# First-layer expert weights centred at the end of the graph stage: a graph layer and a mixture of experts on one core

## The diff under test

The folds move from steps 1 and 2 to the ends of steps 16 and 17. TensorE now makes the whole centred weights (a centring matrix instead of the mean alone), two experts at a time, in four PSUM banks that are free by then; ScalarE and VectorE take lead and rest straight from PSUM. VectorE's four sums fall away. The peaks are taken from the weights as loaded, after steps 2 and 3, with a bound that covers the fold; the scale is made after step 4. Rests are made two experts at a time. The bias parts are made behind the table.

```diff
-        RESTS = [(0, 3), (3, 7), (7, 11), (11, 16), (16, 16), (16, 16)]
+        QUARTERS = 4
+        RESTS = 2 * QUARTERS
+        RESTS_AT = {B: (0, 2), B + 1: (2, 4), B + 3: (4, 6), B + 4: (6, 8)}
...
-        fold_banks = [bank_l, bank_r, bank_l, bank_r]
+        fold_banks = [bank_a[0], bank_a[1], bank_p, bank_g]
...
+                made(pool.affine_select(out=centre[:], in_=centre[:], compare_op=ALU.not_equal, fill=1.0 - 1.0 / D, base=0,
+                                        pattern=[[-1, P]], channel_multiplier=1))
...
+            def lead_of_weights(q, layer):
+
+                if layer == 0:
+                    act.wait_ge(folds_made, q + 1)
+                else:
+                    act.wait_ge(dve_c, DVE_SCALE)
+                act.activation(part_of_weights(q, layer, False), whole_weights(q, layer), ACT.Copy,
+                               scale=scale_f[:, layer:layer + 1]).then_inc(act_c, 1)
...
-                if 8 <= i < 12:
-                    lead_of_weights(i - 8)
+                if 8 <= i < 8 + QUARTERS:
+                    lead_of_weights(i - 8, 1)
+                if i in (B + 2, B + 3):
+                    for q in range(QUARTERS // 2 * (i - B - 2), QUARTERS // 2 * (i - B - 1)):
+                        lead_of_weights(q, 0)
...
+                    q, layer = piece % QUARTERS, 1 - piece // QUARTERS
+                    dve.wait_ge(act_c, piece + 1)
+                    made(dve.scalar_tensor_tensor(out=part_of_weights(q, layer, True), in0=whole_weights(q, layer),
+                                                  scalar=scale_f[:, layer:layer + 1], in1=part_of_weights(q, layer, False),
+                                                  op0=ALU.mult, op1=ALU.subtract), False)
...
-            def fold(q):
-                dve.wait_ge(folds_made, q + 1)
-                part = w1f[:, q * E // FOLDS:(q + 1) * E // FOLDS, :].rearrange("p e h -> p (e h)")
-                dve.tensor_tensor(part, part, fold_banks[q][:], ALU.add).then_inc(folds_added, 1)
...
-                              i >= B and rest_of_weights(*RESTS[i - B])),
-                      i == B + 2 and parts_of_bias())
+                              i in RESTS_AT and rest_of_weights(*RESTS_AT[i])))
...
+                if i == 2:
+                    dve.wait_ge(biases_in, 16 * 5)
+                    dve.wait_ge(w1_in, 16)
+                    dve.tensor_reduce(peak3[:, 2:3], b1_in[:], AX_X, ALU.max, apply_absolute_value=True)
+                    dve.tensor_reduce(peak3[:, 0:1], w1f[:].rearrange("p e h -> p (e h)"), AX_X, ALU.max,
+                                      apply_absolute_value=True)
                 if i == 3:
-                    dve.wait_ge(w1_in, 16)
-                    fold(0)
-                    fold(1)
-                if i == 4:
-                    fold(2)
-                    fold(3)
                     dve.wait_ge(w2_in, 16)
...
+            weave(parts_of_bias())
...
-                pe.matmul(fold_banks[q][:], minus_mean[:], w1f[:, es, :].rearrange("p e h -> p (e h)"),
+                pe.matmul(fold_banks[q][:], centre[:], w1f[:, two_experts(q), :].rearrange("p e h -> p (e h)"),
                           start=True, stop=False)
-                pe.matmul(fold_banks[q][:], part_row[:], b1_row[:, es, :].rearrange("p e h -> p (e h)"),
+                pe.matmul(fold_banks[q][:], part_row[:], b1_row[:, two_experts(q), :].rearrange("p e h -> p (e h)"),
                           start=False, stop=True).then_inc(folds_made, 1)
...
-                if i == 1:
-                    pe.wait_ge(biases_in, 16 * 4)
+                if i == B:
+                    pe.wait_ge(biases_in, 16 * 5)
                     pe.wait_ge(w1_in, 16)
+                    pe.wait_ge(adj_t_ready, T * B)
                     fold(0)
                     fold(1)
-                if i == 2:
+                if i == B + 1:
+                    pe.wait_ge(v_ready, 2 * B)
                     fold(2)
                     fold(3)
...
+                if isinstance(g.n, int) and g.n == 0:
+                    pe.wait_ge(bias_steps, 7)
```

More of the change, by code:

```diff
@@ L93, in gnn_moe_kernel @@
         minus_mean = sb("minus_mean", [P, P])
+        centre = sb("centre", [P, P])
         part_row = sb("part_row", [1, P])
         b1_row = sb("b1_row", [1, E, H])
+        b1_in = sb("b1_in", [P, E * H // P])
         b2_in = sb("b2_in", [P, D])
@@ L100, in gnn_moe_kernel @@
         has_expert = sb("has_expert", [P, 2, P], BF16)
-        peak2 = sb("peak2", [P, 2])
-        peak_all = sb("peak_all", [P, 2])
+        peak3 = sb("peak3", [P, 3])
+        peak_all = sb("peak_all", [P, 3])
         peak_c = sb("peak_c", [P, 2])
@@ L183, in gnn_moe_kernel, with whole_weights, part_of_weights @@
         bank_t, bank_h, bank_y = [bank_x, bank_z], bank_a, [bank_p, bank_g]
+        def whole_weights(q, layer):
+            if layer == 0:
+                return fold_banks[q][:].rearrange("p (e h) -> p e h", e=2)
+            return w2f[:, two_experts(q)].rearrange("p e c d -> p e (c d)")
+        def part_of_weights(q, layer, rest):
+            return w_all[:, two_experts(q), 2 * layer + int(rest), :]
         def parts_of(row):
@@ L193, in gnn_moe_kernel @@
         biases_in = sem("biases_in")
-        folds_made, folds_added = sem("folds_made"), sem("folds_added")
+        folds_made = sem("folds_made")
         pads_out = sem("pads_out")
@@ L326, in adj_loads @@
             return g.turn + g.par
-        RESTS = [(0, 3), (3, 7), (7, 11), (11, 16), (16, 16), (16, 16)]
+        QUARTERS = 4
+        RESTS = 2 * QUARTERS
+        RESTS_AT = {B: (0, 2), B + 1: (2, 4), B + 3: (4, 6), B + 4: (6, 8)}
         U = 4
         ACT_PARTS = 3
-        POOL_BLANK, POOL_ALL = 5, 25
-        DVE_SHIFT, DVE_FOLD, DVE_PEAK, DVE_SCALE, DVE_ALL = 6, 8, 9, 15, 31
+        POOL_BLANK, POOL_ALL = 5, 27
+        DVE_SHIFT, DVE_FOLD, DVE_PEAK, DVE_SCALE, DVE_ALL = 6, 8, 9, 17, 17 + RESTS
         class Tile:
@@ L368, in expert_numbers, with two_experts @@
             return numbers
-        FOLDS = 4
-        fold_banks = [bank_l, bank_r, bank_l, bank_r]
+        def two_experts(q):
+            return slice(2 * q, 2 * q + 2)
+        fold_banks = [bank_a[0], bank_a[1], bank_p, bank_g]
         block = ctx.enter_context(nc.Block())
@@ L401, in load_rest @@
                     sp_e.wait_ge(pool_c, POOL_BLANK)
-                    for dst, src in ((b1_row[:], b1.unsqueeze(0)), (b2_in[0:E, :], b2), (b2_in[32:32 + E, :], b2),
-                                     (b2_in[64:64 + E, :], b2)):
+                    for dst, src in ((b1_row[:], b1.unsqueeze(0)), (b1_in[:], b1.rearrange("e (k h) -> (e k) h", h=E * H // P)),
+                                     (b2_in[0:E, :], b2), (b2_in[32:32 + E, :], b2), (b2_in[64:64 + E, :], b2)):
                         sp_e.dma_start(dst, src).then_inc(biases_in, 16)
@@ L474, in constants @@
                 made(pool.memset(before[:], 1.0))
+                made(pool.memset(centre[:], -1.0 / D))
                 made(pool.memset(upto[:], 1.0), True)
+                made(pool.affine_select(out=centre[:], in_=centre[:], compare_op=ALU.not_equal, fill=1.0 - 1.0 / D, base=0,
+                                        pattern=[[-1, P]], channel_multiplier=1))
                 made(pool.affine_select(out=before[:], in_=before[:], compare_op=ALU.is_gt, fill=0.0, base=0,
@@ L520, in _ @@
             pool.wait_ge(dve_c, DVE_PEAK)
-            pool.partition_all_reduce(peak_all[:], peak2[:], P, RMAX).then_inc(peak_ready, 1)
+            pool.partition_all_reduce(peak_all[:], peak3[:], P, RMAX).then_inc(peak_ready, 1)
             pipeline(B, 1, graphs)
@@ L880, in rest_of_weights @@
                 for piece in range(lo, hi):
[L881 to L885, removed]
+                    q, layer = piece % QUARTERS, 1 - piece // QUARTERS
[3 more added lines that the diff above has]
+                                                  op0=ALU.mult, op1=ALU.subtract), False)
                     yield
-            def fold(q):
-                dve.wait_ge(folds_made, q + 1)
-                part = w1f[:, q * E // FOLDS:(q + 1) * E // FOLDS, :].rearrange("p e h -> p (e h)")
-                dve.tensor_tensor(part, part, fold_banks[q][:], ALU.add).then_inc(folds_added, 1)
             def parts_of_bias():
                 mid, low = slice(32, 64), slice(64, P)
-                dve.wait_ge(biases_in, 16 * 4)
+                dve.wait_ge(biases_in, 16 * 5)
                 s = Steps(dve, bias_steps, 0, 7)
@@ L951, in between @@
                     assert count[0] == DVE_FOLD
-                if i == 3:
-                    dve.wait_ge(w1_in, 16)
-                    fold(0)
-                    fold(1)
-                if i == 4:
-                    fold(2)
-                    fold(3)
+                if i == 2:
+                    dve.wait_ge(biases_in, 16 * 5)
+                    dve.wait_ge(w1_in, 16)
```

(24 more changed lines are left out.)

## The program it belongs to

```python
xn  = layernorm(x) * gamma + beta                       # x: 16 graphs x 512 nodes x 128
L   = eye - s_out[:, :, None] * adj * s_in[:, None, :]  # s = 1/sqrt(row and column sums of adj)
x   = x + softplus(xn @ W_self + (L @ xn) @ W_neigh)
z   = layernorm(x)
top2, w = top_k(z @ Wg + bg + bias, 2), softmax of the two      # 8 experts
x   = x + sum over the two of w * (relu(z @ W1[e] + b1[e]) @ W2[e] + b2[e])   # 128 -> 256 -> 128
```

## The kernel as it stood

| What | Value |
|---|---|
| time, median of 3 runs | 419.86 us (419.32 to 420.52) |
| the profiled execution's own time, and its span | 419.96 us, 418.2 us |
| busy over the span: TensorE, VectorE, ScalarE, GpSimd | 81%, 85%, 74%, 41% |
| busy from 30 to 60 us, of 30: TensorE, VectorE, ScalarE | 29.58, 24.83, 20.77 us |
| busy from 80 to 160 us, of 80: TensorE, VectorE, ScalarE | 68.93, 73.82, 71.43 us |
| busy from 210 to 220 us, of 10: TensorE, VectorE, ScalarE | 2.34, 9.62, 2.57 us |
| lead of half a layer's weights on ScalarE, 128x1024, four from 91.9 to 127.0 us | 1.15 us each |

### Profiler output for the unedited kernel

The page is one execution under the profiler, slowest core; times in us unless marked ns, Lnnn a source line. Parts: engine busy times, 40 slices in busy tenths (PEclk is TensorE's granted clock), DMA queues, the critical chain, the costliest instruction groups (busy, mean ns, idle before and its releaser), DMA issues.

```text
span 418.2 us, 13383 instructions
## 1 busy us (share of the span) xinstructions
PE 339.3 (81%) x3995; PEld 307.1 (73%) x3995; DVE 357.0 (85%) x1395; ACT 309.7 (74%) x763; POOL 171.1 (41%) x301
## 2 busy tenths in 40 slices
PE   2699999898888898978722299999899999999970
PEld 1566988887777887867612198888888888888860
DVE  2747999998998999999998369999989999999980
ACT  4567587998989797976121189889889999999950
POOL 8200002616070524335075115555555555555561
PEclk9999999999999999999655579999999999999995
DMA  6974054747475464502021344565553344333200
GB/s 215 323 247 136 21 178 135 237 165 242 152 226 179 135 216 155 182 31 100 2 98 68 103 146 131 160 197 167 162 163 110 106 116 113 89 84 78 56 2 0
DMA packets 51497, 56.74 MB, mean 136 GB/s; under 512 B 6492, under 2 KB 39670, under 8 KB 51457
## 3 DMA queue, kind: packets, MB, share of 16 engines
q1 hardware_dynamic: 44434, 43.40, 34.6%
q0 software_dynamic: 6016, 12.74, 8.5%
q10 hardware_dynamic: 1008, 0.14, 0.2%
HBM read 39.67 MB, written 18.41 MB: 139 GB/s over the span
## 4 chain that ended last, share of the span: by engine, by line
PE 32%; DVE 27%; issue 12%; ACT 11%; SPq 9%; DMA 4%; POOL 1%; ACTq 1%; POOLq 0%; DVEq 0%
PE bank_a L1243 3%; PE bank_a L1245 3%; PE bank_a L1244 3%; ACT unread L558 3%; DVE x L799 3%; SPq L428 3%; ACT adj_t L567 3%; DVE pre L757 2%; SPq L429 2%; SPq L425 2%; PE bank_z L1111 2%; DVE u_rows L724 2%; PE bank_p L1253 2%; SPq L418 2%; DVE st L782 2%
## 5 line engine op out<-in xcount | busy, mean ns | idle before, releaser
L526 POOL DMA_INDIRECT out_dram<-yo,rows_in x92 | 90.4, 982 | 86.4 <-DVE yo L1043 62.8
L510 POOL DMA_INDIRECT sorted_rows<-pay_all,slot_all x64 | 64.2, 1004 | 109.3 <-DVE pay_all L855 92.7
L673 ACT ACTIVATE w_two<-w_all 128x768 f16 x92 | 77.7, 845 | 0.5 <-issue 0.2
L1030 DVE SCALAR_TENSOR_TENSOR hl<-bank_a,hh 128x512 f16<-128x512 f32 x92 | 63.5, 690 | 15.1 <-ACT hh L668 10.3
L1111 PE MATMUL bank_z<-sv,adj_t 128*128 128x128 f32 x512 | 66.0, 285 | 10.8 <-ACT sv L588 10.8
L1111 PEld LDWEIGHTS bank_z<-sv,adj_t 128*128 128x128 f32 x512 | 62.5, 200 | 13.0 <-ACT sv L588 13.0
L1243 PE MATMUL bank_a<-xt,w_two 128*128 128x128 f16 x368 | 67.6, 221 | 1.3 <-ACT w_two L673 1.3
L1244 PE MATMUL bank_a<-xt,w_two 128*128 128x128 f16 x368 | 67.6, 221 | 0.0
L1245 PE MATMUL bank_a<-xt,w_two 128*128 128x128 f16 x368 | 67.6, 221 | 0.0
L668 ACT ACTIVATE hh<-bank_a 128x512 f16<-128x512 f32 x92 | 54.9, 597 | 16.2 <-PE bank_a L1245 14.4
L1082 PE MATMUL bank_a<-ident,adj_s 128*128 128x128 f32 x256 | 42.5, 292 | 7.7 <-DMA adj_s<-in_adj_dram 7.7
(11 more groups left out here) (216 smaller groups left out, 995.5 us busy)
## 6 DMA issues: line engine op xcount, KB each, us to landing
adj_s<-in_adj_dram SPq DMA_DIRECT2D x15, 1024.0 KB, 6.1
rows_in<-sorted_rows SPq DMA_DIRECT2D x92, 130.0 KB, 2.1
x_s<-in_x_dram SPq DMA_DIRECT2D x16, 256.0 KB, 5.7
xr_s<-in_x_dram SPq DMA_DIRECT2D x16, 256.0 KB, 6.1
sorted_rows<-blank_rows SPq DMA_DIRECT2D x29, 130.0 KB
out_dram<-yo,rows_in POOLq DMA_INDIRECT x92
adj_s<-in_adj_dram SPq DMA_DIRECT2D x4, 256.0 KB, 5.5
w1f<-in_L_ffn_W_dram SPq DMA_DIRECT2D x1, 1024.0 KB, 9.1
```

Of the source, the lines that this page charges most:

```text
L510: pool.indirect_dma_start(sorted_rows[:, :], bass.IndirectOffsetOnAxis(ap=slot_all[:, g.ring, t:t + 1], axis=0), pay[g.ring][:, t, :], Non ...
L526: pool.indirect_dma_start(out_rows, bass.IndirectOffsetOnAxis(ap=rows_in[:, n % RING, TOKEN:TOKEN + 1].bitcast(I32), axis=0), yo[n % U][:] ...
L673: act.activation(w_two[g.out][:, 1, 0:ACT_PARTS].rearrange("p i h -> p (i h)"), w_all[:, bass.ds(e, 1), 0:ACT_PARTS, :].rearrange("p e i h ...
L1030: dve.scalar_tensor_tensor(out=hl[g.par][:], in0=bank_h[g.par][:], scalar=0.0, in1=hh[g.par][:], op0=ALU.max, op1=ALU.subtract).then_inc(h ...
```

## Forecast, written ahead of the run

The prediction took TensorE alone to carry the chain of waits in the fill and VectorE to limit the drain. It summed 419.9 - 7.5 - 0.5 - 1.2 = 410.7 us, range 407 to 416.

## Timing with the edit

The edit saved 2.6% of the run time.

The changed kernel takes 409.09 us (median of 4 runs, 408.29 to 409.29) against 420.19 us before (419.32 to 420.83) in the same session: a ratio of 0.974 with a 95% interval of 0.971 to 0.977, so 11.1 us less. The profiled execution took 409.19 us, with a span of 407.1 us.

What follows compares the result with a forecast made beforehand.

Steps and rivals of the forecast that it cites:

- 7.5 us from the fill: While the pipeline fills: most of the 8.0 us taken out of TensorE's chain of waits is kept, 7.5 us.
- 0.5 from the full stage: Full stage: ScalarE's four leads of 1.15 us shrink to half the columns; ScalarE only sometimes limits, so about 0.5 us.
- 1.2 from the drain: While the pipeline drains, VectorE is the limit: 3.2 us less work, 2 us given back for the folds, 1.2 kept.
- the two blocks, 8.0 us: Fill: TensorE works on folds from 24.56 to 28.57 and 36.21 to 40.23 us, 4.0 us each, ahead of the next transposes.
- its searches fall into waits: Fill: VectorE's peak searches land in waits it has anyway, before the first product; no size given.
- the reason given for keeping most of the 8.0 us: Fill: the loads wait for TensorE and not the reverse, so 7.5 us of the 8.0 is kept.
- priced at 0.6 to 0.68 us: Drain: 8 of 512 columns at about 0.6 to 0.68 us, some 5.2 us, replace 16 rests at 0.42, 6.6 in all.
- 1.8 us of work: Drain: the bias parts, estimated at about 1.8 us from ops of that size, go behind the table, where VectorE waits.
- part of 2 us: Drain: 2 us given back for a delayed last product and ranks, a delayed root, and last rests in the final step.
- the way to slower: Fill keeps only 2 us; second folds at half clock in the drain cost 6 us: 424 us; slower by over 0.3%, 0.05.

## Review

### Why the prediction was right

The forecast was 410.7 us as a sum of 7.5 us from the fill, 0.5 from the full stage and 1.2 from the drain; 409.1 us was measured.

**Main cause.** The kernel is faster because the pipeline fills sooner: 8.5 of the 11.1 us are gained by the third graph's combining on VectorE, a step that comes once for each graph and takes TensorE's product (57.20 us before, 48.68 after). Two chains of work ran there side by side, and the change shortened both. Before, two blocks of fold matmuls, 4.0 us each, stood in TensorE's. With those matmuls alone put back, the third combining came at 55.80 us and the kernel took 418.1 us. With VectorE's four sums, its searches for the greatest magnitudes and the scale alone put back at their old places, TensorE still free, it came at 53.66 us and the kernel took 415.2 us. Taking the folds off TensorE alone would thus have brought 3.5 of the 8.5 us (57.20 less 53.66), and VectorE's part alone 1.4 (57.20 less 55.80); together they bring 8.5, more than the sum, because each chain hid what the other gave up.

**What was wrong in it.** The prediction had TensorE alone carry the chain, and took its gain from the two blocks, 8.0 us of which 7.5 are kept. That VectorE loses its sums and that its searches fall into waits was a remark without a price. The times between combinings show where that fails:

| Kernel | first combining, us | from first to second | from second to third |
|---|---|---|---|
| before | 33.28 | 13.87 | 10.05 |
| VectorE's work put back | 29.77 | 13.97 | 9.92 |
| TensorE's matmuls put back | 34.78 | 11.53 | 9.49 |
| changed kernel | 30.43 | 9.50 | 8.75 |

Only the first block was TensorE's alone: freed of it, the first combining comes 3.5 us sooner. From there on VectorE was full too, and taking the second block off TensorE alone gained nothing. It could have been read before the change: from 39.3 us to its third combining VectorE waited once, for 0.24 us.

```profile
41.21 2.28 DVE L960 TENSOR_REDUCE peak<-w2f 128x1 f32<-128x2048 f32 x1
43.41 2.27 DVE L963 TENSOR_REDUCE peak<-w1f 128x1 f32<-128x2048 f32 x1
...
47.15 1.13 DVE L757 SCALAR_TENSOR_TENSOR pre<-bank_z,s_deg,p_s 128x128 f32<-128x128 f32 x4
...
50.33 0.19 DVE L811 TENSOR_TENSOR lo<-bank_l,roots 128x32 f32<-128x32 f32 x1 [0.24 <-PE bank_l L1129]
...
57.20 1.13 DVE L757 SCALAR_TENSOR_TENSOR pre<-bank_z,s_deg,p_s 128x128 f32<-128x128 f32 x4
```

So the number for the fill came out close in part by luck: the other 5.7 us came off VectorE (sums, searches and scale no longer stand between its combinings), about as much as was counted for the second block and more. The searches did not fall wholly into waits either: the second one ends 0.8 us after the product that the first combining needs, so that one gained 2.85 us and not 3.7. And the reason given for keeping most of the 8.0 us, that the loads wait for TensorE and not the reverse, does not hold for the first graphs: in the changed kernel VectorE waited 2.60 us for a load of x, and this load leads the new chain. What it costs is not shown.

The 1.4 us for VectorE's part alone are rough. With TensorE's matmuls put back the first combining came 1.5 us later than before, though the matmuls themselves took as long: TensorE began its first graph 0.5 us later, and four matmuls ahead of them took 1.91 us instead of 1.12, at full clock in both. Why is not shown.

**Full stage.** 0.5 us was forecast for ScalarE's halved leads (the first of the two parts of the weights). By the 15th combining 0.4 us more had been gained. It had grown by 0.4 us in each of two stretches between combinings, those in which the second and the fourth lead stood before (103.7 and 127.0 us), and fell by 0.3 us later. That the leads did it is argued from these landmarks; no run has them alone.

**Drain.** 1.2 us was forecast and 1.6 measured at the table. The rests (the second parts of the weights, on VectorE) were priced at 0.6 to 0.68 us; they took 0.74, or 0.66 from start to start. With the bias parts put back ahead of the table of tiles, the table came 1.3 us later, where 1.8 us of work had been counted. The folds were thought to give back part of 2 us; a kernel without any folds made its table only 0.55 us sooner. The half clock that the forecast named as the way to slower did come, for the second half of the second pair of folds (2.08 and 2.07 us for a 128x512 matmul instead of 1.1). It came between the ranks (each row's place among the rows of its pair of experts) made at 194.2 us and those of the next graph, and TensorE had the time: behind the folds it still waited 1.03 us for VectorE's choice.

**Not forecast.** The tile stage took 0.65 us less (184.1 us from the copy of the table to the end, 184.7 before). TensorE's clock came back sooner there: 0.59 on average in the second 5 us after the copy of the table, 0.50 before. In the runs with one part changed this stretch took 183.8 to 186.1 us, so the 0.65 us is not put down to the change.

### What to carry to other kernels

When a stage seems held by one engine, look for the second longest chain before you count the gain: here the engine whose matmuls were busy 29.58 of 30 us was the right one to relieve, but alone that would have brought 3.5 of 8.5 us. The sign to look for is a stretch in which the neighbour hardly waits, whatever its average. The Trainium skill, "Perfetto Trace Analysis", section "Identifying the Most-Contended Engine", says to optimize the engine with the highest occupancy first, and to judge TensorE by its weight loads and its share of the peak rate rather than by its matmuls. By weight loads the trace agrees on which, but narrowly (25.52 of 30 us, against 24.83 for VectorE), and the run with VectorE's work put back shows that its neighbour has to be relieved with it.

One-off work belongs where its engine waits anyway, and often that is in the drain of a pipeline, on an engine that waits there: the same matmuls cost 7.1 us at the table when they were put back into the fill, and 0.55 us in the drain. In a run in which the clock fell behind them in the drain, VectorE's wait for the ranks behind them was 1.7 us longer (2.63 us instead of 0.92). Follow a landmark that recurs once for each item through both traces; it tells in which stage a difference arose, which busy shares do not.

### What the runs showed of the hardware

Matmuls that seem to cost time in a draining stage can be paid for by the clock, but not reliably. With the first pair of folds in front of it, TensorE's product for the last graph ran at full clock in the changed kernel, 3.84 us for 32 matmuls. Without folds TensorE stood idle for 1.90 us before it, its granted clock fell from 1.00 to 0.50 (of its two levels, from 2.4 to 1.2 GHz) at about 189 us, and the product took 5.46 us. But in two of the four profiled executions with the folds in front the clock fell right behind them, and the product took 5.34 us (VectorE's early work put back) and 5.46 us (bias parts put back ahead of the table). In the second of these the folds began within 0.01 us of those of the changed kernel. The Trainium skill, "TensorE: Matmul & The Clock Gate", section "What's actually happening", puts it so: "the default state is throttled, and activity releases the throttle." The run without folds agrees, with 1.90 us idle before the clock fell; the other two do not, since there the clock fell while TensorE ran matmuls without a gap (busy 5.00 of 5.00 us from 190 to 195 us).

VectorE took as long for a rest from PSUM as from SBUF: 0.733 to 0.740 us in the changed kernel and 0.734 to 0.744 us in the kernel without folds, for 128x512 float32, with a float16 operand from SBUF in both cases.
